# Transformer block with expert routing: side work of the attention loop spread over all sixteen units, q's projection across the seam of two batches, and another order of the first loads and stacks

**Profiler page.** How to read it: one execution, slowest core, us unless ns; L and a number is a source line. 1 busy time by engine, 2 the same in 40 slices (tenths; PEclk the granted TensorE clock), 3 DMA queues, 4 the chain that set the end, 5 groups by cost and what they waited for, 6 DMA issues and landing times.

```text
span 475.2 us, 7382 instructions
## 1 busy us (share of the span) xinstructions
PE 366.9 (77%) x2368; PEld 133.2 (28%) x2368; DVE 299.3 (63%) x902; ACT 308.8 (65%) x389; POOL 196.6 (41%) x190
## 2 busy tenths in 40 slices
PE   3379899899899899899999999520126896888750
PEld 2213223223233233232233222100015553443330
DVE  4836758859859859859769554679986562441010
ACT  1179998999999999999998999325603342323220
POOL 5724215325324334334235102010007688888754
PEclk9969999999999999999999999855555999888895
DMA  4563303223233233133123200131002355554422
GB/s 113 152 232 83 98 1 100 61 80 89 60 88 82 57 102 80 50 108 83 46 81 87 70 25 1 46 98 59 1 0 78 106 116 104 106 96 75 87 22 22
DMA packets 41023, 36.16 MB, mean 76 GB/s; under 512 B 4460, under 2 KB 38540, under 8 KB 40724
## 3 DMA queue, kind: packets, MB, share of 16 engines
q1 hardware_dynamic: 34836, 29.20, 21.5%
q0 software_dynamic: 6144, 6.43, 8.2%
HBM read 14.33 MB, written 8.54 MB: 48 GB/s over the span
## 4 chain that ended last, share of the span: by engine, by line
PE 39%; DVE 20%; ACT 11%; POOL 11%; issue 10%; DMA 4%; SPq 2%; POOLq 1%; DVEq 0%; ACTq 0%
PE pv_ps L1446 15%; PE s_ps L1432 10%; ACT probs L469 10%; POOL out L715 7%; DVE qk_aug L1165 4%; POOL qk_aug L701 3%; PE m_ps L1456 2%; DVE k_rest L789 2%; PE m_ps L1367 2%; PE m_ps L1360 2%; PE pv_ps L1620 2%; PE m_ps L1344 2%; DVE k_part L791 2%; DMA qk_aug<-h_rows,idx_in 2%; PE s_ps L1597 1%
## 5 line engine op out<-in xcount | busy, mean ns | idle before, releaser
L469 ACT ACTIVATE probs<-s_ps 128x1024 f32<-128x1024 f32 x256 | 252.7, 1025 | 31.7 <-PE s_ps L1432 31.2
L1446 PE MATMUL pv_ps<-probs,v_aug 128*32 128x512 f32 x1024 | 137.4, 609 | 0.1
L1432 PE MATMUL s_ps<-qk_aug 64*128 64x512 bf16 x512 | 100.7, 392 | 16.7 <-ACT probs L469 8.1
L1432 PEld LDWEIGHTS s_ps<-qk_aug 64*128 64x128 bf16 x512 | 24.7, 93 | 155.5 <-ACT probs L469 119.6
L715 POOL DMA_INDIRECT out<-more,idx_out x32 | 52.9, 1654 | 14.3 <-issue 8.5
L701 POOL DMA_INDIRECT qk_aug<-h_rows,idx_in x32 | 34.6, 1081 | 56.6 <-issue 54.0
L873 DVE STREAM_TRANSPOSE pv_sb<-pv_ps 128x512 f32<-128x512 f32 x32 | 22.7, 710 | 26.0 <-PE pv_ps L1446 26.0
L586 POOL TENSOR_SCALAR ve<-mv 128x4 f32<-128x4 f32 x15 | 3.4, 230 | 71.3 <-DVE mv L759 70.3
L605 POOL CAST q_part<-qf 128x512 bf16<-128x512 f32 x7 | 7.5, 1068 | 60.0 <-DVE qf L782 60.0
L1620 PE MATMUL pv_ps<-probs,more 128*128 128x512 f32 x56 | 32.2, 724 | 0.0
L1446 PEld LDWEIGHTS pv_ps<-probs,v_aug 128*32 128x32 f32 x1024 | 20.2, 108 | 30.6 <-issue 29.3
(11 more groups left out here) (207 smaller groups left out, 552.9 us busy)
## 6 DMA issues: line engine op xcount, KB each, us to landing
qk_aug<-q_part SPq DMA_DIRECT2D x48, 128.0 KB, 2.4
qk_aug<-k_part SPq DMA_DIRECT2D x48, 128.0 KB, 2.4
h_rows<-h2e SPq DMA_DIRECT2D x8, 528.0 KB, 3.2
more<-in_w SPq DMA_DIRECT2D x16, 256.0 KB, 3.5
mod_b<-mod_rows SPq DMA_DIRECT2D x2, 1280.0 KB, 7.8
x_in_sb<-in_x SPq DMA_DIRECT2D x8, 256.0 KB, 3.2
out<-x SPq DMA_DIRECT2D x8, 256.0 KB, 2.3
qk_aug<-h_rows,idx_in POOLq DMA_INDIRECT x32, 2.8
```

The source lines that it names most:

```text
L469: nc.scalar.activation(probs[u % 4][:, 2 * half:2 * half + 2, :], s_ps[:, 2 * half:2 * half + 2, :], ACT.Exp).then_inc(s["exp_done"], 1)
L1432: ins = mm(s_ps[:, 2 * half + j, :], k_aug[b.par][rows_of, pair_of, kt * P:(kt + 1) * P], q_aug[b.par][rows_of, pair_of, :], start=True, s ...
L1446: ins = mm(pv_ps[32 * j:32 * j + VC, hg % 2, :], v_aug[b.par][:, kt, hg * HG + j, :], probs[u % 4][:, j, :], start=kt == 0, stop=kt == T - ...
```

**Starting point.**

| what | us |
|---|---|
| profiled execution, its own time | 477.05 |
| its span | 475.2 |
| busy in the span: PE, DVE, ACT, POOL | 366.9, 299.3, 308.8, 196.6 |
| start to the first exponential (ACT L469) | 25.7 |
| a middle batch, first exponential to first exponential (200.02 to 234.97) | 34.95 |
| PE, ACT, DVE, POOL busy in that batch | 33.50, 31.86, 27.13, 12.60 |
| last batch's attention (269.92 to 301.10) | 31.18 |
| from there to the end | 174.10 |

**Task.**

```python
h = layernorm(x) * (1 + ca) + sa
Q, K, V = heads(h @ Wq.T + bq), heads(h @ Wk.T + bk), heads(h @ Wv.T + bv)
probs = softmax(Q @ K.T / sqrt(8))                 # 16 heads, 512 x 512 each
inter = probs.at[..., 0].set(0); inter = inter / clip(inter.sum(-1), 1e-9)
x = x + ga * ((0.5 * probs + 0.5 * inter) @ V @ Wo.T + bo)
h = layernorm(x) * (1 + cb) + sb
route_vals, routes = top_k(softmax(h @ Ws + bs).T, 512)      # 8 experts, 4096 tokens
out = (gelu(h[routes] @ W1 + b1) @ W2 + b2) * route_vals
x = x + gb * scatter_add(out, routes)
```

**Change tried.** TensorE's pieces get other units. For the batches after the first, k moves from units 5 and 6 to 1 and 2; v, in two pieces in units 7 and 8 before, is four pieces in units 6 to 9; bounds move from 9 to 5. h2's transposition, one piece in unit 10, is two in units 10 and 11; the routing follows in unit 12. x's transposition, in unit 0 for the next batch, becomes two pieces in units 13 and 14 for the batch after the next. q's two pieces, in units 1 and 2, are in unit 15 (for the batch after the next) and in the following unit 0. VectorE's program order follows. At the start, `cst` is loaded ahead of the biases, the late part of `wmod` counts among the late loads, GpSimd clears `q_aug[1]` later, and ScalarE issues the DMAs of the first k stack.

```diff
+            sp.dma_start(cst[:, P:C_N], consts[:, P:C_N]).then_inc(s["rest_in"], 16)
             for dst, src in ((cols[0:ROWS, 0:1], bq[0:P:2, :]), ...
-            for dst, src in ((cst[:, P:C_N], ...), (wmod_sb[:, 2 * D:6 * D], ...)):
-                sp.dma_start(dst, src).then_inc(s["rest_in"], 16)
-            for dst, src in ((wo_sb[:, :], wo), ...
+            for dst, src in ((wmod_sb[:, 2 * D:6 * D], wmod[:, 2 * D:6 * D]), (wo_sb[:, :], wo), ...
                 sp.dma_start(dst, src).then_inc(s["late_in"], 16)
...
-            stack_qk(Batch(0, 0))
+            stack_qk(Batch(0, 0), only=("q_split",))
...
         def _(act):
+            act.wait_ge(stack_zeroed[0], 2)
+            for i, steps in enumerate(PART_STEPS):
+                act.wait_ge(s["k_split"], steps)
+                for t in range(TERMS):
+                    if K_PART[t] == i:
+                        act.dma_start(k_aug[0][t:P:STEP, :, :], k_parts[i][:, :]).then_inc(qk_in[0], 16)
...
-                if not first(b):
-                    router_exp(b.plus(-1))
+                    if u == 13 and not first(b):
+                        router_exp(b.plus(-1))
...
         def _(pool):
-            zero(q_aug[1], stack_zeroed[1])
             pool.wait_ge(s["k_split"], 1)
...
             values(b0)
+            zero(q_aug[1], stack_zeroed[1])
             clear_values(1)
...
+                if loads_ahead(b):
+                    rstd(ve1, rs1, mv1, b.plus(2).n, "aggr1", "ve1_done", "rstd1")
                 if not last(b):
                     values(nx)
                     residual(nx)
-                if loads_ahead(b):
-                    rstd(ve1, rs1, mv1, b.plus(2).n, "aggr1", "ve1_done", "rstd1")
...
         def _(dve):
             def body(b):
+                if first(b):
+                    modulate1(nx)
                 if hp:
                     pv_out(pv, 3)
-                if hn:
-                    modulate1(nx)
-                if hp:
                     combine(pv, 3)
                     attn_t_out(pv)
                 if hn:
                     q_out(nx)
                     q_square(nx)
-                pv_out(b, 0)
-                if hp:
-                    residual1(pv)
-                combine(b, 0)
+                if first(b):
+                    pv_out(b, 0)
+                    combine(b, 0)
                 if hn:
                     k_out(nx)
                     k_square(nx)
+                    split_k(nx)
                 if hp:
+                    gate_y(pv)
+                    pv_out(b, 0)
+                    stats_x1(pv)
+                    combine(b, 0)
                     ln2_apply(pv)
-                if hn:
-                    split_k(nx)
+                    if hn:
+                        bound(nx)
+                if loads_ahead(b):
+                    ln1(ahead_of)
                 pv_out(b, 1)
+                combine(b, 1)
                 if hn:
                     v_out(nx)
+                if first(b):
                     bound(nx)
+                if hn:
+                    row_maxima(nx)
+                if loads_ahead(b):
+                    ln1_apply(ahead_of)
                 if hp:
                     h2_t_out(pv, 0)
-                combine(b, 1)
-                if hn:
-                    row_maxima(nx)
+                pv_out(b, 2)
                 if hp:
                     logits(pv)
-                pv_out(b, 2)
+                combine(b, 2)
                 if loads_ahead(b):
-                    ln1(b.plus(2))
-                combine(b, 2)
+                    modulate1(ahead_of)
                 if hp:
                     router(pv)
-                if loads_ahead(b):
-                    ln1_apply(b.plus(2))
...
         def _(pe):
             def body(b):
-                x_at, q_at, k_at, v_at, bound_at, row_at = (3, 4, 6, 8, 10, 12) if first(b) else (0, 1, 5, 7, 9, 11)
+                k_at, bound_at, v_at, row_at = (5, 9, 7, 12) if first(b) else (1, 5, 6, 9)
+                v_tiles = (range(0, 2), range(2, 4)) if first(b) else [range(i, i + 1) for i in range(T)]
                 for u in range(UNITS):
...
-                    if hn and u == x_at:
+                    if first(b) and u == 2:
                         x_t(nx)
-                    if hn and u - q_at in (0, 1):
-                        q_proj(nx, u - q_at)
+                    if first(b) and u in (3, 4):
+                        q_proj(nx, u - 3)
+                    if hn and hp and u == 0:
+                        q_proj(nx, 1)
+                    if hn and u - k_at in (0, 1):
+                        k_proj(nx, u - k_at)
                     if hp and u in (3, 4):
                         project(pv, u - 3)
-                    if hn and u - k_at in (0, 1):
-                        k_proj(nx, u - k_at)
-                    if hn and u - v_at in (0, 1):
-                        v_proj(nx, u - v_at)
                     if hn and u == bound_at:
                         bounds(nx)
-                    if hp and u == 10:
-                        if hn:
-                            pe.wait_ge(s["bound_read"], nx.n + 1)
-                        h2_tr(pv)
+                    if hn and 0 <= u - v_at < len(v_tiles):
+                        v_proj(nx, v_tiles[u - v_at])
                     if hn and u == row_at:
                         row_maxima(nx)
-                    if hp and u == 11:
+                    if hp and u in (10, 11):
+                        if hn and u == 10:
+                            pe.wait_ge(s["bound_read"], nx.n + 1)
+                        h2_tr(pv, u - 10)
+                    if hp and u == 12:
                         route(pv)
+                    if loads_ahead(b) and u in (13, 14):
+                        x_t(b.plus(2), u - 13)
+                    if loads_ahead(b) and u == 15:
+                        q_proj(b.plus(2), 0)
```

More of the change, by code:

```diff
@@ L334, in load_x, with stack_qk @@
                 sp.dma_start(x_in_sb[n][:, :, :], dram_tiles(x, n)).then_inc(x_in[n], 16)
-            def stack_qk(b):
+            def stack_qk(b, only=("q_split", "k_split")):
                 if b.at_least(2):
@@ L341, in stack_qk @@
                 for done, parts, part_of, stack in (("q_split", q_parts, Q_PART, q_aug), ("k_split", k_parts, K_PART, k_aug)):
+                    if done not in only:
+                        continue
                     for i, steps in enumerate(PART_STEPS):
@@ L373, in _ @@
                 sp.dma_start(dst, src).then_inc(s["wv_in"], 16)
-            for dst, src in ((cst[:, P:C_N], consts[:, P:C_N]), (wmod_sb[:, 2 * D:6 * D], wmod[:, 2 * D:6 * D])):
-                sp.dma_start(dst, src).then_inc(s["rest_in"], 16)
-            for dst, src in ((wo_sb[:, :], wo), (bo_b[:, :], bo.to_broadcast([P, D])), (ws_sb[:, :], ws),
+            for dst, src in ((wmod_sb[:, 2 * D:6 * D], wmod[:, 2 * D:6 * D]), (wo_sb[:, :], wo), (bo_b[:, :], bo.to_broadcast([P, D])), (ws_sb[:, :], ws),
                              (bs_b[:, :], bs.to_broadcast([P, E])), (b1_sb[:, :, :], b1), (b2_sb[:, :], b2)):
@@ L460, in _ @@
             nc.scalar.activation(k_parts[0][:, :], kf[:, :], ACT.Copy).then_inc(s["k_split"], 1)
+            act.wait_ge(stack_zeroed[0], 2)
+            for i, steps in enumerate(PART_STEPS):
+                act.wait_ge(s["k_split"], steps)
+                hold(act)
+                for t in range(TERMS):
+                    if K_PART[t] == i:
+                        act.dma_start(k_aug[0][t:P:STEP, :, :], k_parts[i][:, :]).then_inc(qk_in[0], 16)
             def body(b):
@@ L573, in clear_values @@
                 pool.wait_ge(s["v_ones"], 2 * i + 1)
-                pool.wait_ge(s["rest_in"], 32)
+                pool.wait_ge(s["rest_in"], 16)
                 nc.gpsimd.tensor_scalar(v_aug[i][:, 0, :, 2 * DK + 1], v_aug[i][:, 0, :, 2 * DK],
@@ L901, in attn_t_out, with gate_y @@
                 nc.vector.transpose(attn_t[:, :], attn[:, :, :].rearrange("p a c -> p (a c)")).then_inc(s["attn_t_ready"], 1)
-            def residual1(b):
+            def gate_y(b):
                 dve.wait_ge(s["y_done"], 2 * b.n + 2)
@@ L913, in residual1, with stats_x1 @@
                                         ).then_inc(s["x1_ready"], 1)
+            def stats_x1(b):
                 dve.wait_ge(s["x1_ready"], b.n + 1)
@@ L978, in _ @@
             modulate1(b0)
-            dve.wait_ge(s["rest_in"], 32)
+            dve.wait_ge(s["rest_in"], 16)
             for dst, c0, w in ((head, C_HEAD, 32), (blk, C_BLK, P), (low, C_LOW, P), (iota, C_IOTA, SR),
@@ L1005, in _ @@
             nc.vector.tensor_tensor(gates, gates, sgn, ALU.mult).then_inc(s["mod_steps"], 1)
-            dve.wait_ge(s["late_in"], 96)
+            dve.wait_ge(s["late_in"], 112)
             dve.wait_ge(s["mod_steps"], 5)
@@ L1014, in body @@
                 hn, hp = not last(b), not first(b)
+                ahead_of = b.plus(2)
+                if first(b):
+                    modulate1(nx)
```

(37 more changed lines are left out.)

**Predicted.** The prediction took TensorE to set the pace in a middle batch. It summed 3.1 (start) + 1.2 (batches 1 to 5) + 0.7 (batch 6) + 0.3 (last) - 0.4 (batch 0) = 4.9 us faster: 473.0 us, range 471.0 to 475.8.

**After the run.** About level: a run takes 0.43% more time than it did.

The changed kernel took 479.55 us (median of five, 479.34 to 479.88) against 477.41 us for the kernel before, run beside it (477.02 to 477.94): ratio 1.0043, with an interval of 1.0031 to 1.0055. It is slower by 2.1 us, where 473.0 us was forecast, and outside the range of 471.0 to 475.8.

The account below looks back on a forecast made before the run.

Parts of the forecast that it names:

- The stall: At the seam, k's first piece in unit 1 waits for q's readout behind VectorE's last group: TensorE stalls 1.5 us.
- the forecast's own terms: At the seam, VectorE's work before and through q's readout, counted from 202.44, ends about 206.3; TensorE gets there at 204.85.
- The forecast's rival: Seam stall nearer 3 us, k split and h2 also delayed; costs 1.2 us in six batches, 480 us; chance 0.04.
- the length of a middle batch without the stall: In a middle batch, six units with whole pieces at 2.27 and ten with halves or small ones at 1.96: 33.2 us.
- the forecast gain of 0.25 us a batch: Batches 1 to 5 each fall from 34.95 to 34.7 us, seam wait included; 1.2 us together.
- Batches 0, 6 and 7: Batch 0 takes up q's half and x's, losing 0.4 us; batch 6 loses them, gaining 0.7; last batch gains 0.3.
- The start: Before the first scores: earlier q, k split and shift's transfer bring scores at about 22 instead of 25.0 us, gaining 3.1.

Follow-up runs that it names:

- the two others: The changed kernel with v in two whole pieces (units 6 and 7), 481.86 us; the changed kernel with the first k stack issued by SyncE, 480.63 us.

**Why the prediction was wrong.**

It forecast 4.9 us faster, and the kernel became 2.1 us slower. **The main cause of the slower time is the seam of two batches.** k's first projection for the next batch was put in unit 1 (a batch's attention is 16 units of TensorE's work), where it must wait until VectorE has read q out of the same bank, and q's readout stands behind the last group's transposition, combination and second transposition. TensorE was idle for 1.22 us there, and the interval from one unit's weighing of the values to the next was 3.56 us where its neighbours take 2.27. With q's readout moved ahead of the combination, and nothing else, the batch fell from 35.48 to 34.19 us and the kernel to 471.78 us, 1.3% below the kernel before (ratio 0.9871, 0.9854 to 0.9887). The rest of the new order by itself shortens a batch by 34.95 - 34.19 = 0.76 us; the seam's 1.29 us turn that into a loss of 0.53 us.

Step by step:

- **The stall was foreseen, with its cause and nearly its size**: 1.5 us forecast, 1.29 us measured (the forecast's own terms, 202.44 + 0.72 + 1.55 + 0.71 + 0.75, end at 206.17 and not at 206.3, which gives 1.32). The forecast's rival, a stall near 3 us because k's split and h2 come late too, did not happen: between 90 and 265 us TensorE waited in no batch for either. The rival's time of 480 us was near the measured one for another reason.
- **The step that failed is the length of a middle batch without the stall**: six units with whole pieces of 2.27 us and ten with halves or small ones of 1.96 us, 33.2 us together. With the stall taken away the batch measured 34.19 us, 0.99 us more, and with that the forecast gain of 0.25 us a batch became a loss of 0.53. Three things make up 0.95 of it:
  - A piece cut in two is not half as long. v's quarter with two matmuls kept TensorE 0.42 us where four take 0.64, so its four units took 2.06 us each and not 1.96: 0.4 us. The halves of x and h2 took 0.37 us where the whole takes 0.59, and their four units 2.01 (one with the exponential's delay on top): 0.2 us. The forecast had divided the whole piece by two.
  - The router's exponential, moved on ScalarE from the batch's end to behind unit 13's, held ScalarE up by 0.36 us, as its logits came late, and the next scores waited for ScalarE: 0.35 us. With this exponential alone put back, the batch took 35.13 us where it had taken 35.48. The forecast gave it no price at all, although the diff shows the move, and although ScalarE is within 0.1 us of being the limit in a unit of 2.0 us.
- **Batches 0, 6 and 7** were forecast at +0.4, -0.7 and -0.3 us and came at +0.90, +0.04 and +0.39. Batch 6 became 1.30 us shorter (34.60 to 33.30) when q's readout was moved ahead, and 0.45 us shorter when the exponential was put back. Batch 7 became 0.57 us shorter with the exponential put back, which turns its +0.39 into -0.18, so there the exponential is all of the loss. In batch 0, 0.65 of the 0.90 us lie in its last seven intervals, where it takes on x's and q's pieces for a later batch, and 0.25 in the first nine, whose pieces also moved and of which the first two ran in part at a granted clock of 0.50.
- **The start was over-estimated**: 3.1 us forecast, 1.85 us measured at the first scores, and less in the other traces (five kernels with nearly the same start give 1.27 to 1.85). q was read at 12.12 to 12.87 us and the shift's transfer issued at 19.49, both as forecast. But the forecast let k's transfers land as fast as before. With both stacks in flight the 16 DMA engines were full (busy share 1.05 and 1.14, against 0.76 to 0.79 from one issuer), and the last transfer of k landed 3.94 us after its issue, at 23.13. The forecast had the shift's transfer land last, at about 22. With k's stack issued by SyncE again the first scores started at 24.15 us in one run; as one of its issues took 0.7 us longer than the others, what ScalarE's issuing brought is at most 1.0 us and may be much less.

The Trainium skill, "DMA: Bandwidth & Descriptors", section "Rules for kernel authors", says that spreading DMAs over several issuing engines does not help bandwidth, as all run on the same 16 DMA engines, and only saves issue time. In the traces the transfers of the two issuers did slow each other: the landing of k's grew from a median of 2.8 us (kernel before) to 3.6. On the rate the traces differ: one issuer at 0.6 us a transfer had left the engines at a share of 0.76, and with the second the rate rose from 200 to 275 GB/s before they were full.

What the traces add up to: start -1.84, batches 1 to 5 +2.66, batches 0, 6 and 7 +1.33, rest +0.15, together +2.3 us, the difference of the two spans. Against the forecast of -4.9 us that is 7.2 us too much: 3.9 in batches 1 to 5, 1.9 in batches 0, 6 and 7, 1.25 in the start and 0.15 behind the attention. The start itself varied: the first weighing of values (`pv_ps`) came at 27.28 to 27.86 us in five kernels with nearly the same start, and batch 0's first two intervals took 4.85 to 6.09 us in the five kernels that share its new order, where its other fourteen took 30.12 to 30.19. So terms under 0.6 us at the start, and 1.2 us with those two intervals, are not to be read from one trace.

**What to carry to other kernels.**

When pieces of work are moved to even out the units, list for each its new producer and consumer on the in-order engines. A piece that shares a bank with the one before it is only as early as that one's readout, and here one readout moved ahead of 2.3 us of other work was worth 7.8 us over six batches. Price a split piece by a measured short one, not by a half of the long one. Price every small instruction that changes place on an engine with under 0.1 us of slack in a unit by what it waits for, not by its own 0.2 us.

**What the runs showed of the hardware.**

- The fp32 pieces here behave as if they had a fixed part: two 128x128 matmuls took 0.42 us, four 0.64 us, so 0.11 us each and 0.20 us once; two transposes took 0.37 us and four 0.59, so 0.11 us each and 0.15 us once. These are estimates from two sizes each, at a granted clock of 1.00.
- ScalarE's exponentials last 1.02 us each, but where it is not kept waiting they follow each other every 0.95 us (seven in 6.74 us in the kernel before: (6.74 - 1.02) / 6). Fifteen in a row at units of 2.06 us took 15.24 us, one every 1.02 us, without an idle gap in the record: a solid bar is not yet the engine's fastest pace. The Trainium skill, "ScalarE: Activation LUTs", section "What ACT_TABLE_LOAD costs", states an overlap of about 93 ns between activations one behind the other; the trace's 0.07 us agrees roughly.
- With one issuer the DMA engines' share stayed at 0.74 to 0.81 through the stacks of 128 KB transfers (stretches of 2 us, two kernels); with two it passed 1.0, and k's transfers took 0.8 to 1.0 us longer to land (medians 2.6 and 2.8 us, then 3.6).
- TensorE's granted clock was 0.50 (1.2 GHz) at the first scores, after 6.65 us in which the engine was idle in the changed kernel, and rose to 1.00 (2.4 GHz) only after work had begun again: at about 29.9 us with the exponential put back, 30.7 in the changed kernel, 32.1 with q's readout ahead and 32.9 in the two others. Batch 0's first two intervals took 4.85, 5.34, 5.89 and 5.93 to 6.09 us in this order. The time of the rise differed among kernels whose work there was the same, which is why one trace says little of this stretch.
